# Attention preludes of a four-layer metaformer kernel: query transposes by tile, another order of values and keys, GpSimd copies, and a later start of weight transfers

### Which function is being tuned?

```python
q = scale * (x @ wq + bq);  k = x @ wk + bk;  v = x @ wv + bv        # per head, T = 256 tokens
rel_h = einsum('bnhwc,hkc->bnhwk', q_unscaled, Rh)                   # Rh, Rw: tables of relative offsets
rel_w = einsum('bnhwc,wkc->bnhwk', q_unscaled, Rw)
attn = softmax(q @ k.T + rel_h[..., :, None] + rel_w[..., None, :])  # attention 3: causal, no rel
y = (attn @ v) @ proj_w + proj_b
```

### What was edited?

- Queries are transposed for token tile 0 first and then for tile 1, into other banks, with separate copies out of PSUM; scores begin once the first parts of queries and keys are copied.
- The filler ahead of the query transposes goes from 3, 6, 7 and 0 calls (attentions 0 to 3) to 0, 1, 1 and 0, between the two tiles; the filler ahead of attention 3's layer norm transposes goes from 9 to 13 calls.
- The matmuls of v stand behind the key transposes in attentions 1 and 2, on both sides of the transposes in attention 3, and ahead of the relative terms in attention 0. VectorE copies v after the queries in attentions 1 to 3, and works tile by tile on keys and queries.
- In attention 0 GpSimd, not VectorE, copies the relative terms into q.
- The queue waits for the last load of relative terms to land before it issues weight transfers.

```diff
-        B_QT0, B_QK, B_REL, B_V = (0, 2), (1, 2), (3, 4, 5, 6), 7
-        B_KT, B_QT = (0, 1, 2), (3, 4, 5)
+        B_QT0, B_QK, B_REL, B_V = (0, 2), (1, 2), (3, 4, 5, 6), (7, 5, 5, 5)
+        B_KT, B_QT_FIRST, B_QT_SECOND, B_QT_REST = (0, 1, 2), 3, (0, 1), 4
...
                             for along in range(sides(n)):
                                 sp.dma_start(rel[:, t, along].rearrange("p r n -> p (r n)"), rel_ap(n, t, along))\
                                     .then_inc(rel_in[t], 16)
+                        sp.wait_ge(rel_in[TT - 1], 16 * sum(sides(i) for i in range(n + 1)))
...
             def attn(n):
+                for t in range(TT if n == 0 else 0):
+                    pool.wait_ge(rel_in[t], 16)
+                    pool.tensor_copy(q_st[:, t, :, HD:HD + SIDE], rel[:, t, 0].rearrange("p r n -> p n r")).then_inc(q_rel_pool, 1)
...
+                def keys(b):
+
                     act.wait_ge(kT_psum, 3 * n + b + 1)
-                    act.activation(kT[:, 2 * b:2 * b + 2, :].rearrange("p a t -> p (a t)"), bank[B_KT[b]][:, :], ACT.Copy).then_inc(kT_act, 1)
-                for b in (0, 2):
-                    act.wait_ge(qT_psum, 3 * n + b + 1)
-                    act.activation(qT[:, 2 * b:2 * b + 2, :].rearrange("p a t -> p (a t)"), bank[B_QT[b]][:, :], ACT.Copy).then_inc(qT_act, 1)
+                    rows = HD + SIDE if n == 0 else P
+                    act.activation(kT[0:rows, 2 * b:2 * b + 2, :], bank[B_KT[b]][0:rows, :].rearrange("p (a t) -> p a t", a=2), ACT.Copy)\
+                        .then_inc(kT_act, 1)
+
+                keys(0)
+                if n == 0:
+                    keys(1)
+                else:
+                    keys(2)
+                act.wait_ge(qT_psum, 4 * n + 1)
+                act.activation(qT[:, 0:4, 0:P], bank[B_QT_FIRST][:, :].rearrange("p (a t) -> p a t", a=4), ACT.Copy).then_inc(qT_act, 1)
+                act.wait_ge(qT_psum, 4 * n + 2)
+                act.activation(qT[:, 0:2, P:T], bank[B_QT_SECOND[0]][:, 0:T].rearrange("p (a t) -> p a t", a=2), ACT.Copy).then_inc(qT_act, 1)
+                if n == 0:
+                    keys(2)
+                act.wait_ge(qT_psum, 4 * n + 4)
+                act.activation(qT[:, 4:6, :].rearrange("p a (t k) -> p t a k", t=TT),
+                               bank[B_QT_REST][:, :].rearrange("p (t a k) -> p t a k", t=TT, a=2), ACT.Copy).then_inc(qT_act, 1)
...
-                stay_warm(9 if BLOCKS[k] == ("attn", 3) else 5)
+                stay_warm(13 if BLOCKS[k] == ("attn", 3) else 5)
...
-                if ATTN[n]["rel"]:
-                    values(0)
-
-                    if n == 0:
-                        pe.wait_ge(aw_in[0], 80)
-                    pe.wait_ge(qTs_ready, 2 * (n + 1))
-                    for t in range(TT):
-                        for h in range(KC):
-                            cols = sides(n) * REL * NH // 2
-                            pe.matmul(bank[B_REL[2 * t + h]][:, 0:cols], qTs[:, h, t * P:(t + 1) * P], reltab[:, n, 0:cols],
-                                      start=True, stop=True).then_inc(rel_psum, 1)
-                    values(1)
+                if n == 0:
+                    values(0, 1)
+                    pe.wait_ge(aw_in[0], 80)
+                for t in range(TT if ATTN[n]["rel"] else 0):
+                    for h in range(KC):
+                        if t == 0:
+                            pe.wait_ge(qTs_ready, 2 * n + h + 1)
+                        cols = sides(n) * REL * NH // 2
+                        pe.matmul(bank[B_REL[2 * t + h]][:, 0:cols], qTs[:, h, t * P:(t + 1) * P], reltab[:, n, 0:cols],
+                                  start=True, stop=True).then_inc(rel_psum, 1)
...
+                if n == 3:
+                    values(0)
...
-
-                pe.wait_ge(v_ready, n + 1)
-                stay_warm((3, 6, 7, 0)[n], B_V)
+                if n in (1, 2):
+                    values(0, 1)
+
+                def queries(t):
+
+                    if ATTN[n]["rel"]:
+                        pe.wait_ge(q_rel_pool, rel_by_pool(n, t))
+                        if n:
+                            pe.wait_ge(q_rel_ready, rel_by_dve(n, t))
+                    elif t == 0:
+                        pe.wait_ge(q_clear, 1)
+                    for p in range(PAIRS):
+                        if t == 1 and p in (0, 2):
+                            pe.wait_ge(kT_act, kT_copies(n, True) - (2, 1)[p // 2] if n == 0 else kT_copies(n, True) - 1)
+                            pe.wait_ge(kT_dve, kT_copies(n, False) - (2, 1)[p // 2] if n == 0 else kT_copies(n, False) - (1, 0)[p // 2])
+                        if p >= 4:
+                            to = bank[B_QT_REST][:, (2 * t + p - 4) * P:(2 * t + p - 3) * P]
+                        elif t == 0:
+                            to = bank[B_QT_FIRST][:, p * P:(p + 1) * P]
+                        else:
+                            to = bank[B_QT_SECOND[p // 2]][:, p % 2 * P:(p % 2 + 1) * P]
+                        ins = pe.transpose(to, q_st[:, t, 2 * p:2 * p + 2, :].rearrange("p h s -> p (h s)"), ident)
+                        if p == 3 if t == 0 else p % 2 == 1:
+                            ins.then_inc(qT_psum, 1)
+
                 if n == 0:
                     pe.wait_ge(kw_act, 4)
                     pe.wait_ge(kw_dve, 4)
-                if ATTN[n]["rel"]:
-                    pe.wait_ge(q_rel_ready, rel_copies(n, TT - 1))
-                else:
-                    pe.wait_ge(q_clear, 1)
-                for b in range(3):
-                    for p in range(2):
-                        for t in range(TT):
-                            h = 2 * (2 * b + p)
-                            ins = pe.transpose(bank[B_QT[b]][:, p * T + t * P:p * T + (t + 1) * P],
-                                               q_st[:, t, h:h + 2, :].rearrange("p h s -> p (h s)"), ident)
-                    ins.then_inc(qT_psum, 1)
+                queries(0)
+                stay_warm((0, 1, 1, 0)[n], B_S[0][0])
+                queries(1)
+                if n == 3:
+                    values(1)
...
                     if p == 0:
-                        pe.wait_ge(kT_act, kT_copies(n, True))
-                        pe.wait_ge(kT_dve, kT_copies(n, False))
-                        pe.wait_ge(qT_act, 2 * n + 1)
-                    if p == 2:
+                        pe.wait_ge(kT_act, kT_copies(n, True) - 1)
+                        pe.wait_ge(kT_dve, kT_copies(n, False) - 1)
+                        pe.wait_ge(qT_act, 3 * n + 2)
+                        if n == 0:
+                            pe.wait_ge(v_ready, 1)
+                    if p == 1:
                         pe.wait_ge(qT_dve, n + 1)
                     if p == 4:
-                        pe.wait_ge(qT_act, 2 * n + 2)
+                        pe.wait_ge(qT_act, 3 * n + 3)
                     if p >= 2:
                         pe.wait_ge(exp_ready, 4 * (n * PAIRS + p - 1))
...
+                def biased():
+                    for t in range(TT if ATTN[n]["rel"] else 0):
+                        then(dve.tensor_tensor(xb[:, t, :], src[:, t, :], bproj[:, n, :], ALU.add))
+
+                def keysT(b):
+                    dve.wait_ge(kT_psum, 3 * n + b + 1)
+                    first = SLOT if n == 0 else 0
+                    last = SLOT + HD + SIDE if n == 0 else P
+                    dve.tensor_copy(kT[first:last, 2 * b:2 * b + 2, :], bank[B_KT[b]][first:last, :].rearrange("p (a t) -> p a t", a=2))\
+                        .then_inc(kT_dve, 1)
+
+                def offsets_in(t):
                     dve.wait_ge(rel_in[t], 16 * sum(sides(i) for i in range(n + 1)))
                     for along in range(sides(n)):
                         dve.tensor_copy(q_st[:, t, :, HD + along * SIDE:HD + (along + 1) * SIDE],
                                         rel[:, t, along].rearrange("p r n -> p n r")).then_inc(q_rel_ready, 1)
...
+                key(0)
+                query(0)
+                biased()
+                key(1)
+                query(1)
+                if n == 0:
+                    for i in range(4):
+                        dve.wait_ge(kw_psum, i + 1)
+                        dve.tensor_copy(kw_rows(i, 1), kw_bank(i, SLOT + HD + SIDE)).then_inc(kw_dve, 1)
+                    keysT(0)
+                    keysT(1)
+                    values()
+                elif n < 3:
+                    keysT(1)
+                    offsets_in(0)
+                    offsets_in(1)
+                else:
+                    keysT(1)
+                dve.wait_ge(qT_psum, 4 * n + 3)
+                dve.tensor_copy(qT[:, 2:4, P:T], bank[B_QT_SECOND[1]][:, 0:T].rearrange("p (a t) -> p a t", a=2)).then_inc(qT_dve, 1)
+                if n == 0:
+                    keysT(2)
+                if n:
+                    values()
```

(65 more changed lines are left out.)

### Where does the old version spend its time?

One profiled execution on the slowest core, in us unless ns is written; L12 is line 12 of the kernel. 1 busy time (PEld: TensorE's weight loads), 2 busy tenths in 40 slices (PEclk: granted clock), 3 DMA queues, 4 the chain that ended last, 5 costly groups with the idle time before them and its releaser, 6 DMA issues.

```text
span 476.8 us, 9352 instructions
## 1 busy us (share of the span) xinstructions
PE 447.4 (94%) x3260; PEld 385.6 (81%) x3260; DVE 337.3 (71%) x764; ACT 232.0 (49%) x591; POOL 138.4 (29%) x175
## 2 busy tenths in 40 slices
PE   8998999999999899999999897999899999989997
PEld 6776899997676889998677575746699999979997
DVE  3676989995475989996475377421498999887674
ACT  1485455641285665641195058132266565455452
POOL 6011466561011465561001101020055656300000
PEclk9999999999999999999999799999999999999999
DMA  5760155610670155720599403306026566325550
GB/s 156 263 131 2 67 202 154 218 57 1 227 211 1 68 174 174 210 72 0 162 239 246 114 1 92 109 1 231 1 74 211 163 198 197 126 91 182 185 200 20
DMA packets 19364, 62.38 MB, mean 131 GB/s; under 512 B 4041, under 2 KB 6914, under 8 KB 19330
## 3 DMA queue, kind: packets, MB, share of 16 engines
q1 hardware_dynamic: 19330, 61.93, 42.0%
HBM read 59.82 MB, written 2.10 MB: 130 GB/s over the span
## 4 chain that ended last, share of the span: by engine, by line
PE 60%; issue 16%; DVE 7%; ACT 6%; DMA 5%; POOL 3%; SPq 1%; POOLq 0%; DVEq 0%
PE bank L997 23%; PE bank L1005 10%; PE bank L1017 7%; ACT probs L546 5%; PE bank L1019 3%; PE bank L799 2%; PE bank L824 2%; DMA rel<-rel_scratch 2%; PE bank L731 2%; POOL rstd L407 2%; DMA w<-in_M_w_dram 2%; PE bank L692 1%; PE bank L780 1%; PE bank L838 1%; PE bank L974 1%
## 5 line engine op out<-in xcount | busy, mean ns | idle before, releaser
L997 PE MATMUL bank<-xT_hi,w_hi 128*128 128x256 f32 x408 | 109.2, 289 | 1.6 <-issue 1.6
L1282 DVE TENSOR_TENSOR w_lo<-w,w_hi 128x512 fp32r<-128x512 f32 x102 | 96.9, 988 | 2.1
L631 ACT ACTIVATE hid<-bank,b 128x256 f32<-128x256 f32 x150 | 62.8, 471 | 68.7 <-PE bank L997 68.5
L997 PE MATMUL bank<-xT_hi,w_lo 128*128 128x256 f32 x408 | 82.0, 282 | 0.0
L997 PEld LDWEIGHTS bank<-xT_hi,w_hi 128*128 128x128 f32 x408 | 77.9, 191 | 3.9 <-issue 3.8
L460 POOL TENSOR_TENSOR w_hl<-w,consts 128x384 fp32r<-128x384 f32 x50 | 52.5, 1050 | 73.6 <-PE bank L1019 69.9
L997 PEld LDWEIGHTS bank<-xT_hi,w_lo 128*128 128x128 f32 x408 | 63.4, 191 | 0.0
L462 POOL TENSOR_TENSOR w_hl<-w,w_hl 128x384 fp32r<-128x384 f32 x50 | 59.0, 1179 | 3.9
L1005 PE MATMUL bank<-w,hid 128*128 128x192 f32 x308 | 56.4, 327 | 2.5 <-issue 2.5
L583 ACT ACTIVATE w_hi<-w 128x512 fp32r<-128x512 f32 x102 | 58.3, 627 | 0.0
L997 PE MATMUL bank<-xT_lo,w_hi 128*128 128x256 f32 x204 | 57.7, 283 | 0.0
(11 more groups left out here) (169 smaller groups left out, 661.3 us busy)
## 6 DMA issues: line engine op xcount, KB each, us to landing
w<-in_M_w_dram SPq DMA_DIRECT2D x34, 768.0 KB, 5.6
w<-in_M_w_dram SPq DMA_DIRECT2D x33, 576.0 KB, 4.0
w<-in_M_w_dram SPq DMA_DIRECT2D x9, 288.0 KB, 2.9
wqkv<-in_A_wqkv_dram SPq DMA_DIRECT2D x4, 432.0 KB, 7.1
rel_scratch<-relall SPq DMA_DIRECT2D x4, 372.0 KB, 2.3
wproj<-in_A_wproj_dram SPq DMA_DIRECT2D x4, 288.0 KB, 8.3
wqkv<-in_M_w_dram SPq DMA_DIRECT2D x2, 576.0 KB, 23.6
rel<-rel_scratch SPq DMA_DIRECT2D x10, 96.0 KB
```

The source lines that it names most:

```text
L631: ins = act.activation(hid[:, 2 * b + c, :], bank[B_H[b]][:, c * T:(c + 1) * T], FUNC[cfg["act"]], bias=b1[:, kb, bass.ds(at, 1)])
L997: ins = pe.matmul(bank[B_H[b]][:, c2 * T:(c2 + 1) * T], w, xs, start=(q == 0), stop=(q == 4))
L1282: dve.tensor_tensor(w1_cols(w1_lo, b), w1_cols(w1[s], b), w1_cols(w1_hi, b).bitcast(F32), ALU.subtract)\
```

### What were the times without the change?

| | |
|---|---|
| median of 3 runs | 475.11 us (474.66 to 476.07) |
| profiled execution | 478.6 us, span 476.8 us |
| mean granted TensorE clock | 0.992 of full |
| TensorE matmul busy | 447.4 us, 94% of the span |
| VectorE, ScalarE, GpSimd busy | 337.3, 232.0, 138.4 us |
| chain that ended last, by engine | TensorE 60%, issue 16%, VectorE 7%, ScalarE 6%, DMA 5%, GpSimd 3% |

### What did the forecast say?

The prediction took serial preludes ahead of each attention's scores, not TensorE's throughput, as the bound. Terms 1.9 + 2.0 + 2.3 + 3.2 = 9.4 us took 475.11 to 465.7 us, raised to 466.3 us for copies; range 463.8 to 470.5 us.

### What happened to the run time?

New time over old: 0.9835, so faster.

The kernel took 467.66 us (median of 4, 467.47 to 467.95) against 474.88 us before it (median of 4, 474.64 to 476.07), a ratio of 0.9835 with a 95% interval of 0.981 to 0.9859, which is 6.7 to 9.0 us (ratios are estimated over the executions; the quotient of these two medians is 0.9848). By the medians the kernel took 7.2 us less; the forecast was 466.3 us, 8.8 us less.

What follows compares the result with a forecast made beforehand.

Steps and rivals of the forecast that it cites:

- That preludes are serial, and what they lose leaves the total: All attentions: scores wait for a serial prelude, not TensorE's throughput; expert weights are prefetched, so 9.4 us leaves the total.
- Attentions 1 and 2, 2.0 and 2.3 us forecast: Preludes there: v's matmuls (0.65 us) leave the chain, relative terms return up to 2 us sooner, part goes back.
- Attention 0, 1.9 us forecast: Prelude there: GpSimd takes copies into q from behind VectorE's three key copies (1.90 us), and filler goes: 1.9 us.
- Attention 3, 3.2 us forecast: Prelude there: four more filler calls keep the clock up, 2.7 us; v leaves the way of the keys, 0.5 us.
- The larger, 2.7 us: Before attention 3's layer norm transposes: filler covers 1.77 us idle; q and k at 2.4 GHz, 2.73 instead of 5.46 us.
- The smaller term, 0.5 us for v leaving the way of the keys: Attention 3's prelude: v's matmuls no longer stand in the way of the keys, 0.5 us.
- The way to slower: Query transposes without filler: TensorE idles, clock falls to 0.50 in three preludes, some 4 us each; about 480 us; slower 0.04.
- The allowance, 0.6 us for copies between queries and first row maxima: Between queries and first row maxima: copies VectorE and ScalarE now have raise the forecast from 465.7 to 466.3 us.

### Why the prediction held in direction and range, and where its sum was off

The change made the kernel 7.2 us faster (474.88 to 467.66 us), and the cause is shorter preludes in attentions 0, 1 and 2: between the layer norms at their heads and ends these three took 2.70, 1.98 and 2.45 us less in the traces, 7.1 us in all, and nothing was lost again in the expert blocks. The forecast was 8.8 us, from a sum of 9.4 us. That the time fell into the range is in part luck: attention 3 was counted 3.2 us too high, and attention 0 gave 0.8 us more than was counted.

**That preludes are serial, and what they lose leaves the total: right.** The expert weights, although their transfers now wait, were there in time; the expert blocks took the same time within 0.4 us each.

**Attentions 1 and 2, 2.0 and 2.3 us forecast, 1.98 and 2.45 us measured: right in sum, not in its parts.** The prediction counted 0.65 us for the matmuls of v leaving the way and at best 2 us for a quicker return of the relative terms once weight transfers are held back, and took some of it off again because the query transposes would stand behind the matmuls of v. In the trace the return gained 0.9 and 1.2 us (5.96 to 5.07 us, 6.39 to 5.16 us); the terms left 0.6 us sooner, since v no longer stands ahead of them; and 0.5 us came behind them. The last was not in the sum, and nothing was lost to v: in attention 1 its matmuls ended at 123.67 us, before the last terms were in (124.52 us). When both token tiles had to be transposed after the last terms again, it took 1.84 instead of 1.08 us from the end of the last copy to the scores, so within the changed kernel transposing the first tile early saves 0.75 us in each of the two. (Against the old order, which needed 1.51 us, it is 0.4 us.) That kernel took 468.97 us, though its interval overlaps that of the changed kernel. The wait of the queue is part of the gain and not all of it. Alone in the kernel before it gave 1.4 us (474.6 us; interval 0.2 to 2.7 us), of which 0.8 us is left when only executions at full clock are compared, and 0.6 us in each of the two attentions by the trace, because filler still stood ahead of the transposes. Taken out of the changed kernel (469.49 us), it cost 0.0 us in one attention and 0.8 us in the other by the trace. Whether a load is late with weight transfers behind it differs from one to the next. The Trainium skill, "DMA: Bandwidth & Descriptors", section "Queues, rings and completion order", says that descriptors are taken up in the order of a ring but that data descriptors carry no barrier, so that a later one may finish first. No view here shows a weight transfer land ahead of a load; what the traces show is that a load with weight transfers behind it could come 0.8 us later.

**Attention 0, 1.9 us forecast, 2.70 us measured: the term was too small.** The forecast counted only VectorE's key copies and the filler ahead of the query transposes. That part came to 1.7 us: from the key transposes to the first row maximum it took 4.26 us instead of 5.93. With the two small copies of relative terms put back on VectorE the first row maximum came 1.18 us later in the trace (the kernel took 469.0 us, with an interval that overlaps that of the changed kernel), so that much of the mechanism is shown; the other 0.5 us (no filler, and VectorE's third key copy behind the queries) was not tried alone. Not counted was the order of v: its matmuls now fill the time in which VectorE makes the operand of the relative terms, and q and k start 1.05 us sooner (12.48 to 11.43 us). Their move, along with starting the first half of the relative terms when its own operand is ready, is read from the traces and was not tried alone.

**Attention 3, 3.2 us forecast: this step failed.** It had two terms. The larger, 2.7 us, was the granted clock: in the profiled execution of before TensorE was idle for 1.77 us, then the clock was at 0.50, the 1.2 GHz level, and q and k took 5.46 instead of 2.82 us. The prediction took this for a cost of every execution. It is one of some. The profiled execution took 478.6 us and had a mean clock of 0.992. Of 30 more executions of the same kernel, 18 had a clock of 0.999 or more and a median of 474.86 us, 3 had 0.996, and 9 had 0.993 or less and a median of 478.54 us. With 9 filler calls in the changed kernel, one trace shows 1.76 us idle and then full clock, q and k in 2.82 us; with the queue's wait in the kernel before, another shows 1.76 us idle and then 4.51 us. So the same gap costs 0, 1.7 or 2.6 us on q and k alone. The median that was forecast, 475.11 us, was that of executions with nothing to give back here: the four measured beside the changed kernel were 474.64 to 476.07 us, none near 478.6 us. The filler seems to work as the prediction said, in the executions that need it: over all kernels with 9 calls, 19 of 46 such executions had a mean clock of 0.996 or less, and with 13 calls 2 of 28; without a trace of each, that these falls were at this place is an inference. On the chip where falls were frequent, the kernel before had a median of 476.12 us with 9 calls and 474.89 us with 13, a difference that is not clear of noise (ratio 0.9946 to 1.0006); at full clock the medians were 474.87 and 474.73 us. The Trainium skill, "TensorE: Matmul & The Clock Gate", Part 1, says of a kernel's start that the number of slow matmuls is "run-variable", since the monitor runs freely beside the kernel. The traces show the like in mid-kernel: three executions with the same idle time kept the clock or lost it for a short or a longer stretch.

The smaller term, 0.5 us for v leaving the way of the keys, was 0. From the layer norm's transposes to the first row maximum the old order at full clock took 9.59 us, and the new one 9.62 us. The second half of v moved from ahead of the key transposes to ahead of the scores, where ScalarE's copy had freed TensorE to start at about 267.1 us and v held it until 267.6 us.

**The way to slower: it did not come.** The filler ahead of the query transposes went, TensorE waited 0.3 us for the relative terms of the second tile, and the clock stayed at 1.00 in every one of the changed kernel's four executions.

**The allowance, 0.6 us for copies between queries and first row maxima: seen in one place.** In attention 0 the way from the query transposes to the scores grew by 0.34 us (1.43 to 1.77 us), which is in the 2.70 us above; in attentions 1 and 2 the way behind the last terms became shorter.

The sum with these terms corrected is 2.7 + 2.0 + 2.45 + 0 = 7.1 us, and 7.2 us was measured (6.7 to 9.0 us). That the two agree so closely is chance: against another trace of the old order, at full clock and with 13 filler calls ahead of attention 3, the four preludes give 2.83, 1.86, 3.06 and 0 us, about 7.7 us in all. The difference of the traces before and after, 11.1 us, holds 3.3 us of clock that the medians do not.

### What carries over to other kernels?

Before a term is taken from a trace, hold the profiled execution's own time beside the median: 3.5 us too much, with a mean clock of 0.992, said that a stage at the lower clock was not in the time to be forecast. In a serial prelude, move work that nobody waits for into gaps that are already there, and look at what it then stands ahead of: v gained 1.05 us in one attention and nothing in another, where it only moved from ahead of the keys to ahead of the scores. Filler ahead of a wait can hide part of a gain in that wait, so shorten both together.

### What was unexpected of the hardware?

- The same idle time of TensorE, 1.76 to 1.77 us at one place in the program, was followed by full clock (2.82 us for the q and k matmuls), by a short stretch at the lower level (4.51 us) and by a long one (5.46 us). With 9 filler calls there, 8 executions had a mean clock of 0.996 and 11 of 0.993 or less, of 46.
- Four loads of relative terms, 96 KB each, took 4.7 to 5.5 us from the first issue to the last copy with nothing behind them (ten times, in five traces), and 5.1 to 7.0 us with weight transfers behind them (six times, in three traces). Being followed by weight transfers cost nothing at one time and over 1.5 us at another.
